# Attention of one pair overlapped with the projection of the pair two ahead, on one Trainium2 core

## The chip, the core and the metric

The program runs on one core of one Trainium2 chip. Its engines run at the same time, each from its own in-order queue, and wait for one another through semaphores: TensorE (PE: matmuls and transposes, results into eight PSUM banks), VectorE (DVE), ScalarE (ACT), GpSimd (POOL) and SyncE (SP, which here issues transfers). The metric is the device time of one execution in microseconds. The kernel before was timed three times: 257.49, 258.16 and 259.16 us, median 258.16 us.

## The reference, cut to what matters

`x` has 16 sequences of 128 positions and 256 channels; everything is float32. `ada` makes six vectors a sequence out of `cond`.

```
x = x + attn(_ln(x) * (scale1 + 1) + shift1) * gamma1
x = x + (gelu(fc1(_ln(x) * (scale2 + 1) + shift2)) @ Wfc2.T + bfc2) * gamma2
attn: qkv = xin @ Wqkv.T + bias                         # 16 heads of 16 channels
      qn  = q / |q| * sm_head ;  kn = k / |k|           # norm over 16 channels
      p   = softmax(qn @ kn.T + mask) ; o = p @ v
      return o @ Wproj.T + bproj
```

## The kernel before, in words

The 16 sequences are eight pairs; a pair is one body of the attention phase (bodies 0 to 7; bodies 2 to 5 are one loop for DVE, 1 to 5 for PE, and the code calls a body's kind its `stage`). Then the MLP runs over the same pairs. Each float32 operand of a big product is split into a high and a low part (`split_xm`, `qk_high`/`qk_low`, `o_high`/`o_low`), and three products (high-high, high-low, low-high) are added in PSUM (`split_steps`).

For one pair the chain is: `normalise` (x minus its mean, over its deviation; into `xhat`), `transposes` on PE into bank `b_t`, `modulate` on ACT, `split_xm` on DVE, `qk` and `v` on PE (queries and keys of sequence b into bank `b_qk[b]`, values into `b_t`), `squares` on ACT, `norm_sums` and `norms` on DVE (a reciprocal square root of ten small dependent operations, each waiting for the one ahead through the semaphore `chain`), `qk_norm` on DVE, `qk_transposes` on PE, `qk_high` on ACT, `qk_low` on DVE. Then for each sequence b: `scores` (`b_s`, four banks), `exps` on ACT, `values` (into `b_pv`), `values_out` on ACT, `value_transposes`, `divide` on DVE, `o_transposes`, `o_high` on ACT, `o_low` on DVE, and for both `proj`, `proj_out` on DVE and `residual` on POOL.

A head has 16 channels, so one product of `scores` contracts over 32 rows of the array (two heads, one masked), in one of four row groups r; its result goes to bank `b_s[r]`. `scores(at, b, half)` takes two row groups at a time, 12 matmuls of 256 columns, and there are four such blocks in a body.

In body `at` the pair `at + 1` is projected (`after`), and the last part of pair `at - 1` is finished (`before`). The transposed queries and keys go back into `b_qk`, the bank that held the projection, so the next `qk` has to wait until `qk_low` has read them. Nothing is scheduled by a planner: each engine's order is the order in which its block of the code writes its calls, and every wait is written by hand (`Flow.wait`). Stage 2 and 3 (bodies 6 and 7) already take the first `fc1` blocks of the MLP between their attention steps. A warm-up of `WARM` matmuls on a tile of ones opens PE's queue. The large loads are issued by SP in the order in which they stand in its block.

Of the kernel before, what the change touches and what calls it, by code (L numbers as in the profile page):

```python
# [17 lines left out]
P = 128  # L18
# [6 lines left out]
WARM = 9  # L25
# [3 lines left out]
QUADS = 4  # L29
# [52 lines left out]
def block_kernel(nc, x, cols, rows, bada_rows, consts, maskT, wadaT, wqkvT, wprojT, wfc1T, wfc2T, out):  # L82
# [4 lines left out]
    with ExitStack() as ctx:  # L87
# [141 lines left out]
        def _(sp):  # L229
# [12 lines left out]
            load_x(2)  # L242
            sp.dma_start(wada[:, :, 0:2 * C], wada_in[:, :, 0:2 * C]).then_inc(l_gada, 16)
            sp.dma_start(bada_row[:, :], bada_rows.partition_broadcast(B)).then_inc(l_bada, 16)
            sp.dma_start(wp_raw[:, :, :], wprojT.rearrange("(k p) n -> p k n", p=P)).then_inc(l_proj, 16)
# [28 lines left out]
        def _(act):  # L274
# [4 lines left out]
            def modulate(at, n, t, ready):  # L279

                t.wait(act, at)
                for k in range(KT):
                    for b in range(2):
                        one_b = bass.ds(at.times(2, b), 1)
                        half = slice(b * P, (b + 1) * P)
                        last = nc.scalar.activation(xm[:, k, half], b_t[:, k * TOK + b * P:k * TOK + (b + 1) * P], ACT.Identity,  # L286
                                                    scale=mod[:, 2 * n, k, one_b], bias=mod[:, 2 * n + 1, k, one_b])
# [58 lines left out]
            def part_high(at):  # L346
# [3 lines left out]
                part = bass.ds(at.times(W_PART, -2 * W_PART), W_PART)  # L350
# [3 lines left out]
            def body(at, general, stage, split=False):  # L354

                after = at.ahead(1)
                exps(at, 0, 0, general)
                if stage < 3:
                    squares(after, 0)
                    if split:  # L360
                        part_high(at)
                    squares(after, 1)
                if 0 < stage < 3:
                    o_high(at.ahead(-1), 1)
                exps(at, 0, 1, general)
                if stage < 3:
                    v_out(after)
                else:
                    o_high(at.ahead(-1), 1)
                values_out(at, 0)  # L370
                if stage == 1:
                    modulate(at.ahead(2), 0, t_done, xm_ready)
                exps(at, 1, 0, general)
                if stage == 1:
                    qk_high(after, 0)
                exps(at, 1, 1, general)
                o_high(at, 0)
                if stage in (0, 2):
                    qk_high(after, 0)
                if stage == 0:  # L380
                    modulate(at.ahead(2), 0, t_done, xm_ready)
                if stage < 3:
                    qk_high(after, 1)
                else:
                    gelus(zero(), (0, 1))
                values_out(at, 1)
                if stage == 3:
                    gelus(zero(), (2,))
                    modulate(zero(1), 1, m_t, m_xm)
                    gelus(zero(), (3,))  # L390
                    o_high(at, 1)
                if stage == 2:
                    modulate(zero(), 1, m_t, m_xm)

            def phase1(general):
                body(zero(), general, 0)
                body(zero(1), general, 1)
                with act.Fori(2, NPAIR - 2) as i:
                    body(At(i, 0), general, 1, split=True)
                body(zero(NPAIR - 2), general, 2)  # L400
# [23 lines left out]
            def phases(general):  # L424
                squares(zero(), 0)
                squares(zero(), 1)
                v_out(zero())
                act.wait_ge(l_proj, 16)
                nc.scalar.activation(wp_hi[:, :, :], wp_raw[:, :, :], ACT.Copy).then_inc(s_wphi, 1)
                for b in range(2):  # L430
                    qk_high(zero(), b)
                modulate(zero(1), 0, t_done, xm_ready)
# [15 lines left out]
        def _(pool):  # L448
# [3 lines left out]
            def normalise(at):  # L452
# [5 lines left out]
                centred.wait(pool, at.ahead(-2))  # L458
# [40 lines left out]
            def body(at, general, stage):  # L499
                if 0 < stage < 2:  # L500
                    normalise(at.ahead(2))
                if general:
                    maxima(at, 0)
                if stage == 0:
                    pool.wait_ge(s_rstd1, 1)
                    normalise(at.ahead(2))
                if stage < 3:
                    v_pad(at.ahead(1), 0)
                if general:
                    maxima(at, 1)  # L510
                if stage > 0:
                    residual(at.ahead(-1), 0, y_ready, g_ready, x1_ready)
                if stage < 3:
                    v_pad(at.ahead(1), 1)
                if stage == 1:
                    part = bass.ds(at.times(W_PART, -2 * W_PART), W_PART)
                    for n, (raw, hi, lo) in enumerate(w_split):
                        w_hi_part.wait(pool, at, n - 3)
                        sub(lo[:, part], raw[:, part], hi[:, part]).then_inc(w_lo_part.sem, 1)

            def phase1(general):
# [4 lines left out]
                pool.wait_ge(s_rstd1, 2)  # L526
# [715 lines left out]
```

## Time and profile before

| what | us |
|---|---|
| median of three runs | 258.16 |
| the profiled execution's own time | 257.34 |
| its span from first to last instruction | 255.53 |
| PE busy | 231.8 (91%) |
| DVE busy | 185.7 (73%) |
| ACT busy | 137.9 (54%) |
| POOL busy | 101.7 (40%) |

The profiled execution is taken as a yardstick: its own time is 1.81 us more than its span and 0.82 us less than the median of the three runs. A busy PE is not a PE at its peak, since the record of a matmul includes the time in which it only drains while the next one streams; how long a block of matmuls holds PE is read from the start of its first matmul to the start of the next block. Line numbers (L988) are those of the code above.

### The profile page before, as it was taken

The page shows a single profiled execution, that of the slowest core. Times are in us where ns is not written, and L with a number is a line of the kernel's source. Part 1 is how long each engine was busy: PE and PEld are TensorE (multiplying, and loading weights), DVE is VectorE, ACT ScalarE, POOL GpSimd, SP SyncE. Part 2 cuts the span into 40 slices and gives each one's busy share as a digit, 9 for nine tenths or more (in the row PEclk, how much of TensorE's full clock was granted, in tenths as well). Part 3 has the DMA queues.
Part 4 walks back from the last instruction along what each step waited for, and adds up shares of the span by engine and source line. Part 5 has one row for each costly group of instructions (what it writes and reads, how often), then busy time and mean ns, then how long its engine had stood idle before and what let it go on. Part 6 is the DMA issues. An engine that isn't in the chain of part 4 may idle for free.

```text
span 255.5 us, 6179 instructions
## 1 busy us (share of the span) xinstructions
PE 231.8 (91%) x2239; PEld 207.1 (81%) x2239; DVE 185.7 (73%) x495; ACT 137.9 (54%) x311; POOL 101.7 (40%) x95
## 2 busy tenths in 40 slices
PE   3787599799999999999999979999999999999993
PEld 3674387587788776887877868999999999999993
DVE  4638987969786996978969734768865669956475
ACT  2412737658777696786956848654524243443400
POOL 2224004501814718438172402173535526180753
PEclk9999979799999999999999999999999999999999
DMA  6998053000000000000007100000101010101002
GB/s 226 316 358 281 3 188 147 3 0 3 1 0 0 0 0 0 0 0 0 0 0 285 51 0 4 0 3 0 44 0 41 0 41 0 42 0 41 28 19 85
DMA packets 8804, 14.10 MB, mean 55 GB/s; under 512 B 672, under 2 KB 6720, under 8 KB 8656
## 3 DMA queue, kind: packets, MB, share of 16 engines
q1 hardware_dynamic: 8224, 13.25, 14.8%
q10 hardware_dynamic: 560, 0.62, 0.8%
q8 instruction: 9, 0.15, 0.2%
q14 instruction: 11, 0.09, 0.1%
HBM read 11.73 MB, written 2.13 MB: 54 GB/s over the span
## 4 chain that ended last, share of the span: by engine, by line
PE 57%; DVE 18%; ACT 10%; issue 6%; POOL 5%; DMA 2%; ACTq 1%; DVEq 0%; POOLq 0%
PE bank L942 43%; PE bank L988 4%; ACT xm L286 3%; PE bank L1003 3%; ACT wada L318 3%; POOL xs L481 3%; POOL wq_raw L479 3%; PE bank L932 3%; DMA wada<-in_wadaT 2%; ACT qm_hi L307 2%; PE bank L1017 2%; PE bank L1105 1%; DVE wq_raw L740 1%; DVE qkn L707 1%; DVE bn L636 1%
## 5 line engine op out<-in xcount | busy, mean ns | idle before, releaser
L342 ACT ACTIVATE prob<-bank,col 128x256 f32<-128x256 f32 x64 | 26.8, 474 | 45.1 <-PE bank L942 45.1
L450 POOL TENSOR_TENSOR hid_lo<-prob,hid_hi 128x512 fp32r<-128x512 f32 x16 | 20.9, 1324 | 46.3 <-DVE hid_hi L855 46.3
L479 POOL TENSOR_TENSOR wq_raw<-wq_raw,gam 128x512 f32<-128x512 f32 x15 | 20.0, 1335 | 45.6 <-DVE wq_raw L740 45.6
L942 PE MATMUL bank<-xm_hi,w_hi 128*128 128x256 f32 x128 | 36.4, 285 | 1.4 <-DVE xm_lo L685 1.4
L942 PE MATMUL bank<-w_hi,hid_hi 128*128 128x256 f32 x128 | 36.2, 283 | 0.0
L942 PE MATMUL bank<-xm_lo,w_hi 128*128 128x256 f32 x128 | 36.1, 282 | 0.0
L942 PE MATMUL bank<-xm_hi,w_lo 128*128 128x256 f32 x128 | 36.1, 282 | 0.0
L942 PE MATMUL bank<-w_hi,hid_lo 128*128 128x256 f32 x128 | 35.8, 279 | 0.0
L942 PE MATMUL bank<-w_lo,hid_hi 128*128 128x256 f32 x128 | 35.7, 279 | 0.0
L942 PE MATMUL bank<-wq_hi,xm_hi 128*128 128x512 f32 (+1 forms) x64 | 25.5, 398 | 5.0 <-DVE xm_lo L685 2.5
L286 ACT ACTIVATE xm<-bank,mod 128x128 f32<-128x128 f32 x64 | 24.2, 472 | 4.1 <-PE bank L932 3.7
L855 DVE CAST hid_hi<-prob 128x512 fp32r<-128x512 f32 x32 | 16.0, 519 | 14.3 <-PE bank L942 12.8
L942 PEld LDWEIGHTS bank<-xm_hi,w_hi 128*128 128x128 f32 x128 | 24.1, 188 | 1.8 <-issue 1.8
L942 PEld LDWEIGHTS bank<-xm_hi,w_lo 128*128 128x128 f32 x128 | 24.1, 188 | 0.0
L942 PEld LDWEIGHTS bank<-xm_lo,w_hi 128*128 128x128 f32 x128 | 24.1, 188 | 0.0
L942 PEld LDWEIGHTS bank<-w_lo,hid_hi 128*128 128x128 f32 x128 | 24.0, 188 | 0.0
L942 PEld LDWEIGHTS bank<-w_hi,hid_hi 128*128 128x128 f32 x128 | 24.0, 188 | 0.0
L942 PEld LDWEIGHTS bank<-w_hi,hid_lo 128*128 128x128 f32 x128 | 24.0, 188 | 0.0
L942 PE MATMUL bank<-wq_lo,xm_hi 128*128 128x512 f32 (+1 forms) x64 | 23.2, 363 | 0.0
L942 PE MATMUL bank<-wq_hi,xm_lo 128*128 128x512 f32 (+1 forms) x64 | 23.1, 362 | 0.0
L468 POOL TENSOR_TENSOR vm<-vst,row 128x256 f32<-128x256 f32 x16 | 11.8, 740 | 28.3 <-PE bank L1003 22.0
L988 PE MATMUL bank<-qm_hi,kn_hi 32*128 32x256 f32 x128 | 21.0, 328 | 1.9 <-DVE qm_lo L718 1.9
(128 smaller groups left out, 603.4 us busy)
## 6 DMA issues: line engine op xcount, KB each, us to landing
gam<-gammas_scratch SPq DMA_DIRECT2D x4, 512.0 KB, 5.4
gam<-gammas_scratch SPq DMA_DIRECT2D x1, 2048.0 KB, 7.9
out<-xs SPq DMA_DIRECT2D x7, 256.0 KB, 2.2
xs<-in_x SPq DMA_DIRECT2D x3, 512.0 KB, 9.3
wada<-in_wadaT SPq DMA_DIRECT2D x2, 512.0 KB, 9.0
w_raw<-in_wfc1T SPq DMA_DIRECT2D x1, 1024.0 KB, 11.4
gam<-in_wfc2T SPq DMA_DIRECT2D x1, 1024.0 KB, 12.0
xs<-in_x SPq DMA_DIRECT2D x2, 256.0 KB, 5.0
```

The costliest lines, as they stand in the source:

```text
L286: last = nc.scalar.activation(xm[:, k, half], b_t[:, k * TOK + b * P:k * TOK + (b + 1) * P], ACT.Identity, scale=mod[:, 2 * n, k, one_b], ...
L318: nc.scalar.activation(prob[b][:, r, :], b_s[r][:, :], ACT.Exp).then_inc(p_ready.sem, 1)
L342: last = nc.scalar.activation(hid[:, n, :], b_h[u][:, t * TOK:(t + 1) * TOK], ACT.Gelu_apprx_tanh, bias=col[:, COL_B1 + n:COL_B1 + n + 1])
L450: return nc.gpsimd.tensor_tensor(dst, whole, hi.bitcast(f32), ALU.subtract)
L468: nc.gpsimd.tensor_tensor(vm[:, b, :, 0:D], vst[:, b, :].rearrange("p (h d) -> p h d", d=D), row[:, ROW_VB:ROW_VB + C].rearrange("p (h d) ...
L479: nc.gpsimd.tensor_tensor(yg[:, :, :], yb[:, :, :], gam[g][:, two, :], ALU.mult).then_inc(gated.sem, 1)
L481: nc.gpsimd.tensor_tensor(x1[:, two, :], x1[:, two, :], yg[:, :, :], ALU.add).then_inc(done.sem, 1)
L855: nc.vector.tensor_copy(hid_hi[:, two, :], hid[:, two, :]).then_inc(h_hi.sem, 1)
L932: last = nc.tensor.transpose(b_t[:, k * TOK + b * P:k * TOK + (b + 1) * P], xhat[:, b, k * P:(k + 1) * P], ident)
L942: last = nc.tensor.matmul(dst, a, w, start=start and n == 0, stop=stop and n == len(steps) - 1)
L988: last = nc.tensor.matmul(b_s[r][:, t * TOK:(t + 1) * TOK], k_part[rows32, t, ts], q_part[rows32, t, :, ts], start=(n == 0), stop=(n == 2))
L1003: last = nc.tensor.matmul(b_pv[32 * r:32 * r + 32, c * P:(c + 1) * P], vm[:, b, CQ * r + c, :], prob[b][:, r, c * P:(c + 1) * P], start=Tr ...
```

## The change: what it does

**Scores.** `scores(at, b)` issues all four row groups in each step, so there are two blocks of 24 matmuls in a body and not four of 12. **Depth.** The projection `qk` in body `at` is that of pair `at + 2`, in `b_qk`; the transposed queries and keys of pair `at + 1` go into the score banks `b_s[0]` and `b_s[1]` after the exponentials have emptied these, so `qk` waits for `qk_norm` of the pair ahead (`qkn_ready`) and no more for `qk_low`. `v` of pair `at + 1` stays in body `at`, and `split_xm(at + 2)` waits for it (`v_done`), as `xm_hi` and `xm_lo` exist once. `transposes` and `modulate` run for pair `at + 3`. **End.** A stage 1.5 (body 5) prepares the MLP's first pair, body 6 its second, and `fc1` blocks 0 and 1 move from body 7 to body 6. **Opening.** Pair 1 is normalised, transposed (into `b_s[1]`), modulated and projected before body 0; pair 1's deviation is computed in a chain of its own; 18 warm-up matmuls stand at the start and 20 more ahead of the first `qk`, where there were 9; on SP two loads of `wada` and `bada_row` pass ahead of a part of x.

```diff
@@ tensor engine: scores, transposes, projection
-                    qk_ready.wait(pe, at.ahead(-1), b + 1)
+                    qkn_ready.wait(pe, at.ahead(-1), b + 1)
...
+                if not at.first():
+                    p_ready.wait(pe, at.ahead(-1), QUADS + b + 1)
...
-                    last = nc.tensor.transpose(b_qk[b][:, n * P:(n + 1) * P], qkn[:, b, n * P:(n + 1) * P], ident)
+                    last = nc.tensor.transpose(b_s[b][:, n * P:(n + 1) * P], qkn[:, b, n * P:(n + 1) * P], ident)
...
-                        for r in quads:
+                        for r in range(QUADS):
@@ tensor engine: body (stage 1 in both)
+                scores(at, 0)
+                if stage > 0:
+                    value_transposes(before, 1)
...
+                if stage < 3:
                     v(after)
+                if stage > 0:
                     o_transposes(before, 1)
...
+                scores(at, 1)
...
                 values(at, 0)
+                if 0 < stage < 3:
                     vst_ready.wait(pe, after)
                     for b in range(2):
                         proj(before, b)
                 if stage < 3:
+                    for b in range(2):
+                        qk_transposes(after, b)
...
+                value_transposes(at, 0)
+                if stage < 2:
+                    qk(at.ahead(2), 0)
...
+                o_transposes(at, 0)
...
+                    transposes(at.ahead(3), xhat_ready, t_done, (y_ready, before))
...
+                if stage < 2:
+                    qk(at.ahead(2), 1)
...
+                values(at, 1)
@@ vector engine: body
+                if stage < 3:
+                    link(norm_sums(after, 1))
...
+                    factors = {0: (0, 4, 8), 0.5: (0, 8, B), 1.5: (1, 0, 8), 2: (1, 8, 10)}.get(stage)
+                    norms(None, factors, s_rstd1 if stage < 1 else None, (lambda: o_low(before, 1)) if stage > 0 else None)
...
+                    if stage > 0:
+                        v_done.wait(dve, after)
                     split_xm(at.ahead(2), xm_ready, xm_hi_ready, xm_lo_ready)
```

The start of a loop body on PE, before: `qm` and `kn` are the split queries and keys, `wq` the projection's weights, `xm` the modulated input.

```order
L79 ISA [waits qk_ready]
L988 MATMUL bank<-qm_hi,kn_hi 128x256 [waits p_ready]
L988 MATMUL bank<-qm_hi,kn_hi 128x256
L988 MATMUL bank<-qm_lo,kn_hi 128x256 x2
L988 MATMUL bank<-qm_hi,kn_lo 128x256 x2
...
L942 MATMUL bank<-wq_hi,xm_hi 128x512 [waits qk_ready,xm_lo_ready,xm_hi_ready]
```

The same place now (`pvs` is the copy of the values' product of the pair before):

```order
L79 REGISTER_ALU [waits qk_ready]
L995 MATMUL bank<-qm_hi,kn_hi 128x256 [waits p_ready]
L995 MATMUL bank<-qm_hi,kn_hi 128x256 x3
L995 MATMUL bank<-qm_lo,kn_hi 128x256 x4
L995 MATMUL bank<-qm_hi,kn_lo 128x256 x4
...
L1018 MATMUL bank<-cst,pvs 128x128 [waits pvs_ready]
```

A step of scores has four matmuls and had two, and what follows it is a transposition and no longer the projection of the next pair.

The second half of a loop body on DVE, before, from the normalised queries and keys (`qkn`) on:

```order
L707 TENSOR_TENSOR qkn<-bank,rn 128x512
L726 RECIPROCAL rden<-bank 128x16 [waits pvt_done]
L727 TENSOR_TENSOR o<-bank,rden 128x4x4x16 [waits chain]
L683 CAST xm_hi<-xm 128x512 [waits xm_ready]
L685 TENSOR_TENSOR xm_lo<-xm,xm_hi 128x512 [waits xm_hi_ready]
L716 TENSOR_TENSOR kn_lo<-bank,kn_hi 128x2x128 [waits qk_hi_ready]
L718 SCALAR_TENSOR_TENSOR qm_lo<-bank,cst,qm_hi 128x2x128 x2
L733 TENSOR_TENSOR o_lo<-bank,o_hi 128x2x128 [waits o_hi_ready]
L740 TENSOR_TENSOR wq_raw<-bank,row 128x512 [waits g_ready,proj_done]
```

The same place now:

```order
L707 TENSOR_TENSOR qkn<-bank,rn 128x512
L682 CAST xm_hi<-xm 128x512 [waits xm_ready,v_done]
L684 TENSOR_TENSOR xm_lo<-xm,xm_hi 128x512 [waits xm_hi_ready]
L740 TENSOR_TENSOR wq_raw<-bank,row 128x512 [waits g_ready,proj_done]
L726 RECIPROCAL rden<-bank 128x16 [waits pvt_done]
L727 TENSOR_TENSOR o<-bank,rden 128x4x4x16 [waits chain]
L716 TENSOR_TENSOR kn_lo<-bank,kn_hi 128x2x128 [waits qk_hi_ready]
L718 SCALAR_TENSOR_TENSOR qm_lo<-bank,cst,qm_hi 128x2x128 x2
L733 TENSOR_TENSOR o_lo<-bank,o_hi 128x2x128 [waits o_hi_ready]
```

The split of `xm` (now that of the pair two ahead) comes ahead of the division (`rden`, `o`) and takes on a wait for `v`; the output of the projection (`wq_raw`) moves ahead of the division too.

## Rows read from the trace of the kernel before

**Rows 1.** Windows: opening, body 0, body 3, body 7, MLP; busy time and counts by engine.

```profile
0.00:29.19 29.19, 18.84 (x89) 14.97 (x89) 18.70 (x73) 9.41 (x21) 7.97 (x15) 1.00 0.77 259
29.19:46.16 16.97, 14.61 (x156) 11.78 (x157) 13.94 (x51) 10.58 (x25) 3.37 (x4) 0.90 0.35 127
96.59:112.93 16.34, 15.34 (x178) 12.66 (x174) 13.39 (x35) 12.44 (x27) 8.53 (x9) 1.00 0.00 0
145.40:161.56 16.16, 14.76 (x189) 13.30 (x189) 8.29 (x17) 11.16 (x24) 4.72 (x5) 1.00 0.01 3
161.56:255.50 93.94, 89.98 (x764) 89.78 (x762) 63.99 (x129) 34.42 (x87) 42.88 (x32) 1.00 0.07 23
```

The columns are: window, its length, busy time (instructions) of PE, PE weight load, DVE, ACT, POOL, then PE's granted clock, DMA share, GB/s.

**Rows 2.** Timeline, PE, a loop body: start, us, operation [idle before <-releaser].

```profile
90.00 0.39 PE L988 MATMUL bank<-qm_hi,kn_hi 32*128 32x256 f32 x2
90.90 0.66 PE L1011 MATMUL bank<-cst,pvs 128*128 128x128 f32 x4
95.58 1.08 PE L1003 MATMUL bank<-wada,vm 128*32 128x128 f32 x32 [0.39 <-DVE o_lo L733]
97.50 0.51 PE L942 MATMUL bank<-wq_hi,xm_hi 128*128 128x512 f32 x1
99.12 0.60 PE L1011 MATMUL bank<-cst,pvs 128*128 128x128 f32 x4
101.84 0.44 PE L1017 MATMUL bank<-cst,o 128*128 128x128 f32 x2 [0.62 <-DVE o L727]
```

**Rows 3.** Timeline, PE, start of body 7, where two half blocks of scores are adjacent.

```profile
145.98 0.28 PE L988 MATMUL bank<-qm_lo,kn_hi 32*128 32x256 f32 x4
146.09 0.28 PE L988 MATMUL bank<-qm_hi,kn_lo 32*128 32x256 f32 x4
148.72 0.36 PE L942 MATMUL bank<-xm_hi,w_hi 128*128 128x256 f32 x1 [1.40 <-DVE xm_lo L685]
```

**Rows 4.** Timeline, DVE, the same loop body as rows 2.

```profile
88.21 0.23 DVE L623 TENSOR_TENSOR nt<-rn 128x64 f32<-128x64 f32 x1
89.51 0.23 DVE L630 SCALAR_TENSOR_TENSOR nt<-nt,n 128x64 f32<-128x64 f32 x1
90.66 1.29 DVE L707 TENSOR_TENSOR qkn<-bank,rn 128x512 f32<-128x512 f32 x2
91.87 0.25 DVE L726 RECIPROCAL rden<-bank 128x16 f32<-128x16 f32 x1
92.49 0.42 DVE L683 CAST xm_hi<-xm 128x512 fp32r<-128x512 f32 x1
92.94 0.69 DVE L685 TENSOR_TENSOR xm_lo<-xm,xm_hi 128x512 fp32r<-128x512 f32 x1
99.23 0.75 DVE L636 BATCH_NORM_STATS2 bn<-xs 128x6 f32 x2 [1.65 <-POOL xs L481]
101.07 0.26 DVE L726 RECIPROCAL rden<-bank 128x16 f32<-128x16 f32 x1
101.71 0.68 DVE L689 TENSOR_REDUCE n<-sq 128x32 f32<-128x512 f32 x1
```

**Rows 5.** Timeline, ACT, the same body: the squares.

```profile
101.26 0.60 ACT L292 ACTIVATE sq<-bank 128x512 f32<-128x512 f32 x1 [0.31 <-PE bank L960]
```

**Rows 6.** Timeline, opening and start of body 1.

```profile
4.01 2.18 PE L1111 MATMUL bank<-ones 128*128 128x128 f32 x9 [4.01 <-DVE ones L789]
13.71 0.76 PE L942 MATMUL bank<-wq_hi,xm_hi 128*128 128x512 f32 x1 [2.54 <-DVE xm_lo L685]
22.44 1.25 DVE L626 SCALAR_TENSOR_TENSOR nt<-nt 128x64 f32<-128x64 f32 x1
25.34 1.29 DVE L707 TENSOR_TENSOR qkn<-bank,rn 128x512 f32<-128x512 f32 x2
29.19 0.38 PE L988 MATMUL bank<-qm_hi,kn_hi 32*128 32x256 f32 x2 [1.21 <-DVE qm_lo L718]
46.68 1.41 DVE L685 TENSOR_TENSOR xm_lo<-xm,xm_hi 128x512 fp32r<-128x512 f32 x1
```

More of the change, by code:

```diff
@@ L24 @@
 W_PARTS = 4
-WARM = 9
+WARM = (18, 20)
 W_PART = HID * KT // W_PARTS
@@ L354, in body @@
             def body(at, general, stage, split=False):
-                after = at.ahead(1)
+                after, before = at.ahead(1), at.ahead(-1)
                 exps(at, 0, 0, general)
[L358 to L362, printed above, removed]
+                if stage == 3:
+                    o_high(before, 1)
+                exps(at, 0, 1, general)
                 if 0 < stage < 3:
-                    o_high(at.ahead(-1), 1)
@@ L386, in body @@
+                if stage < 2:
+                    squares(at.ahead(2), 0)
+                if stage < 1.5:
+                    modulate(at.ahead(3), 0, t_done, xm_ready)
+                elif stage < 3:
+                    modulate(zero(0 if stage == 1.5 else 1), 1, m_t, m_xm)
+                if stage < 2:
+                    squares(at.ahead(2), 1)
+                if stage == 3:
+                    gelus(zero(), (1, 2))
+                if split:
+                    part_high(at)
                 values_out(at, 1)
@@ L689, in norm_sums, with norms @@
                 return nc.vector.tensor_reduce(n2[:, b, :], sq[:, b, :].rearrange("p (h d) -> p h d", d=D), AX.X, ALU.add)
-            def norms(last, beside=None, beside_ready=None):
-                link(last)
+            def norms(last, beside=None, beside_ready=None, between=None):
+                if last is not None:
+                    link(last)
                 flat = [a[:, :, :].rearrange("p b h -> p (b h)") for a in (n2, rn)]
@@ L767, in body @@
                 elif stage == 2:
+                    v_done.wait(dve, after)
+                    split_xm(zero(), m_xm, m_hi, m_lo)
+                if stage > 0:
+                    proj_out(before)
+                divide(at, 0)
+                if stage == 1.5:
                     normalise2(zero())
-                elif stage == 3:
+                elif stage == 2:
                     normalise2(zero(1))
-                if 0 < stage < 2:
+                if stage < 3:
                     qk_low(after, 0)
@@ L1107, in ada, with dummies @@
                 last.then_inc(done, 1)
+            def dummies(n, bank):
+                for _ in range(n):
+                    nc.tensor.matmul(bank[:, 0:P], ones[:, :], ones[:, :], start=True, stop=True)
             pe.wait_ge(s_warm, 1)
-            for n in range(WARM):
-                nc.tensor.matmul(b_s[0][:, 0:P], ones[:, :], ones[:, :], start=True, stop=True)
+            dummies(WARM[0], b_s[1])
             pe.wait_ge(l_ada, 16)
```

230 lines of the change are left out of this document (104 added, 126 removed).

## The prediction

> **What bounds the kernel now.** I read the windows by body first [rows 1]. There the reader sees three kernels in one: an opening of 29.19 us in which PE is busy 18.84; eight attention bodies of about 16.3 us; and the MLP, 93.94 us in which PE hardly rests. In a loop body (96.59 to 112.93, 16.34 us) PE is busy 15.34, DVE 13.39, ACT 12.44 and POOL 8.53. So PE sets a body's length, but DVE is only 2 us behind. The timeline of PE then shows how little PE waits there [rows 2]: 0.62 us ahead of the transposition of `o` and 0.39 ahead of `values`, both for DVE; the rest, 16.34 - 1.01 = 15.33 us, is work. Whatever shortens the body has to shorten PE's own stream, and the limit after that is DVE's. The change leaves the MLP's stream from 161.56 on as it was (same blocks, same order), so its 93.94 us are carried over.
>
> **Scores.** A half block of 12 matmuls holds PE from 90.00 to 90.90, 0.90 us [rows 2]: six steps of two row groups, an entry and an exit. A block of 24 has the same six steps with four groups each. What a step of four costs is seen in the trace of before: at the start of body 7 two half blocks are adjacent, overlap, and make steps of four matmuls, and two of these start at 145.98 and 146.09, 0.11 us apart [rows 3]. Six steps in a half block of 0.90 us leave no more than that for a step of two. So a block of 24 costs 0.9 us, a body's scores 1.8 and not 3.6, and PE's need in a loop body falls from 15.33 to **13.5 us**.
>
> The Trainium skill, "TensorE: Matmul & The Clock Gate" (Part 3, measured speedup), gives 3.07 times, not 4, for four row tiles. By that a block would grow by about 0.2 us and the sum by about 3 us; the row of four-matmul steps is this kernel's own and shows none of it.
>
> **The loop body's second limit.** With 1.8 us off PE, the question is which chain closes. The new order makes one: the last `qk` matmul of pair at+2, its square, its sum on DVE, then all that DVE does in its order until it splits the next pair's input, then PE's next `qk`. Its pieces: the square 0.60 [rows 5] and some 0.1 of matmul drain, 0.7; the sum 0.7 [rows 4]; the statistics of a finished pair, 99.23 to 101.07, 1.84; `divide`, 101.07 to 101.71, 0.64; the norms, ten dependent operations at (89.51 - 88.21) / 5 = 0.26, 2.6; `o_low`, not in the rows, taken as half of `xm_lo`'s 0.69, 0.35; `qk_norm`, 90.66 to 91.87, 1.2; the split, 92.49 to 92.94 and 0.69 more, 1.15; `qk` of the first sequence, 97.50 to 99.12, 1.6; two short sets of transposes (six in all), 0.9 by the transposition of four in rows 2; `qk` of the second, 1.6. Sum 13.3 us, just under PE's 13.5. But POOL has moved: its `normalise` now starts after `v_pad`, which waits for `values`, so it runs while DVE splits. Where the two met in body 1, `xm_lo` took 1.41 us and not 0.69 [rows 6, 4]: 0.7 more. The chain is then 14.0, and with a few waits of 0.05 that back-to-back rows don't show **14.2 us**. I take that; the ends are 13.5 (PE's need, no meeting) and 15.3 (below). In it PE's old waits are gone, because `divide` of the pair before now stands ahead of the norms and has `v` to cover it.
>
> Bodies 1, 5 and 6 have a second reciprocal root interleaved with the norms: between 0 and 8 x 0.26 = 2.1, taken as 0.7, since each of its operations is smaller and sits in the other's gap. Body 1 has the statistics of four sequences of x where the later ones have those of a finished pair, about alike. Bodies 1 to 6: 6 x 14.2 + 3 x 0.7 = 87.3. In body 6 two `fc1` blocks stand where `qk` stood, a few tenths less.
>
> **Body 7** was 16.16 us [rows 1], of which 1.40 a wait for `xm_lo` [rows 3]. It loses two `fc1` blocks (12 matmuls of 256 columns each, 0.12 apart like the score steps: 1.4 each), some 1.3 of scores (less than 1.8, since two half blocks overlap there already) and one set of transposes (0.6): need 16.16 - 1.40 - 2.8 - 1.3 - 0.6 = 10.1. But with the filler gone the softmax of the last pair shows: scores 1.0, four exponentials (each like the square, 0.6) with a copy among them 2.9, the second scores 1.0, four exponentials with the copy of the values 3, `fc1` 1.4, transposes, division and `o` transposes 1.4, `fc1` 1.4, `values` 1.0 and the copy of it 0.7, some of it beside each other: **13.4**, between 10.1 and 16.2.
>
> **Opening and body 0.** The warm-up: nine matmuls took 2.18 us [rows 6], so 18 take 4.4 from about 1 us on, and lie under the wait for `wada`. The 20 ahead of `qk` fall into the 2.54 us in which PE waited before its first `qk` [rows 6]: at 0.24 each they take 4.8 and end 2.3 late, at twice that pace in time; both stay in the range. The setup of DVE moved ahead of the first load costs nothing, DVE waits there. The loads that pass ahead of a part of x delay something that is read some 15 us later.
>
> DVE's chain: pair 0's norms lost their second root, and with it operations stretched up to 1.25 us [rows 6] beside POOL's work; pair 1's root and `normalise`, some 2.5 us, go ahead, into a time in which DVE waited for the squares. I put `qk_norm` at 22.0 us and not 25.34, -3.3 (between -0.5 and -4.5). Behind it DVE then has pair 1's split and `modulation` ahead of `qk_low`, and PE pair 1's `qk` (twice 1.6 [rows 2], more at 1.2 GHz) ahead of the first scores: these at 27.9, between 27 and 30, where they were at 29.19 [rows 6].
>
> Body 0 is DVE's alone, with the durations above: sums and the gate row 2.0, statistics 1.8, norms with a second root 3.3, `qk_norm` 1.2, `normalise` 0.7, statistics 1.8, the split after ACT's `modulate` 2.2, `divide` and one `qk_low` 1.8, then PE's `qk`, `values` and transposes 3.5: 18.3, against 16.97 before. Body 1 starts at **46.2**, by chance where it did (29.19 + 16.97 = 46.16), but with pair 2 already projected. Ends 44 and 49: by this layout PE waits there for over 2 us at a time, and in the old body 0 the mean granted clock was 0.90 [rows 1], a stretch at 1.2 GHz after waits for `qm_lo` and `xm_hi`.
>
> **Sum.** 46.2 + 87.3 + 13.4 + 93.94 = 240.8 us of span, 14.7 less than 255.53. The profiled execution's own time was 1.81 above its span, and the median 0.82 above that: 243.4, so **243 us**.
>
> **Rivals.**
> *DVE sets the body* (0.18). For it: 13.39 us busy in 16.34, and its order now waits for `v_done`, `sq_ready` and `proj_done`, each with the whole queue behind it. If two of its present waits of about 1 us in a body (1.65 for the residual is one, [rows 4]) stay, the body is 13.4 + 1.9 = 15.3, six bodies add 6.6: 250. Against: the residual now has 2 us to spare by the chain above. The Trainium skill, "TensorEngine Tiling (Array Packing)" (PSUM Bottleneck), says that packed matmuls may leave the copies out of PSUM as the bound; by that rule this case, 250, would be the likelier one.
> *PE sets the body* (0.14): POOL and DVE miss each other and the opening gains 1.5 more: 243.4 - 6 x 0.7 - 1.5 = 237.7.
> *Four row groups gain nothing* (0.03): PE's need stays 15.3, bodies 15.7, 243.4 + 7 x 1.5 = 254. Rows 3 speak against.
> *Slower: the clock falls in every body* (0.04). In body 0 the mean of 0.90 over 16.97 us is 1.7 us lost at 1.2 GHz, behind PE waits of over 1 us [rows 1, 6]. In the new body PE waits twice, after `v` and ahead of `values`, about 0.7 us together by my layout. Should these be over 1 us each, and the clock fall twice a body, that costs 3.4 us a body, 24 in seven: 267. It decides from 2.2 us a body on, as seven times that is the gain. Against: with waits of 0.62 and 0.39 the loop's clock stays 1.00 [rows 1, 2].
>
> **Numbers.** My forecast has 0.60 and reaches from 239 to 247 (body 13.8 to 14.8, opening and body 0 by 2). With the two middle rivals the range is **237 to 251**; outside are the last two, and tails of the others. A measurement of this kernel can tell about 1%, 2.6 us, from no change (its three runs lie within 0.65%). Faster by over 1%: 0.60 + 0.18 + 0.14, most of the 0.03 and little of the rest, 0.93; within 1%: 0.03; slower: 0.04.
>
> **What would show it.** Right: the first scores of two successive loop bodies 14.2 us apart (13.5: PE alone; 15.3: DVE); a block of 24 score matmuls 0.9 us long with steps of four 0.12 apart; `qk_norm` of pair 0 at 22 and body 1 from 46; body 7 of 13.4; from its end to the end of the program 93.9. Wrong: score steps of 0.2 or more; a granted clock under 1.00 in the loop; a DVE wait for `v_done` or the residual of more than 1 us in each body; an MLP that waits at its start, because its first pair's halves come late.

## The result, and the profile after

The changed kernel takes **255.06 us** (median of six runs, 252.89 to 255.50), the kernel before 258.35 in the runs beside it: ratio 0.9845, 95% interval 0.9815 to 0.9875. The forecast was 243.0, with a range of 237 to 251. The sign was right; of the 15 us forecast 3.3 came. The profiled execution took 253.13 us with a span of 251.0; the layout had a span of 240.8.

The windows of the changed kernel, cut at the first score block of each body (columns as in [rows 1]): opening, bodies 0, 3, 4, 5 and 7, MLP.

```profile
0.00:30.12 30.12, 27.23 (x134) 23.13 (x134) 21.60 (x78) 11.11 (x24) 7.06 (x15) 1.00 0.76 251
30.12:50.21 20.09, 14.45 (x161) 11.99 (x161) 16.79 (x60) 12.30 (x28) 3.88 (x4) 0.83 0.30 107
80.17:95.80 15.63, 13.24 (x178) 11.18 (x174) 14.08 (x34) 11.87 (x28) 8.58 (x8) 1.00 0.00 1
95.80:111.46 15.66, 13.29 (x179) 11.19 (x176) 14.09 (x34) 11.89 (x28) 8.57 (x8) 1.00 0.00 0
111.46:127.47 16.01, 13.04 (x179) 11.13 (x175) 15.00 (x46) 12.07 (x27) 6.55 (x6) 1.00 0.33 133
142.47:157.10 14.63, 10.78 (x166) 9.05 (x163) 4.96 (x11) 10.48 (x21) 3.27 (x3) 1.00 0.01 3
157.10:251.00 93.90, 89.84 (x762) 89.64 (x761) 63.20 (x127) 32.61 (x83) 42.80 (x32) 0.99 0.07 23
```

PE did lose its work: 13.29 us busy in body 4, where it was 15.34 [rows 1]. But the body went only from 16.34 to 15.66. The bound has moved to other engines: DVE is now busier than PE, 14.09 us, 0.70 more than before, for the same operations (the count of 35 holds one that both edges of its window cut). Some operations have therefore grown. The MLP takes what it took, 93.90.

PE's timeline in body 4 (start, us, operation [idle before <- releaser]):

```profile
95.80 0.39 PE L995 MATMUL bank<-qm_hi,kn_hi 32*128 32x256 f32 x4
96.38 0.28 PE L995 MATMUL bank<-qm_lo,kn_hi 32*128 32x256 f32 x4
96.50 0.28 PE L995 MATMUL bank<-qm_hi,kn_lo 32*128 32x256 f32 x4
97.38 0.66 PE L1018 MATMUL bank<-cst,pvs 128*128 128x128 f32 x4 [0.60 <-ACT pvs L326]
99.89 0.44 PE L1024 MATMUL bank<-cst,o 128*128 128x128 f32 x2 [0.42 <-DVE o L727]
101.80 1.08 PE L1010 MATMUL bank<-prob,vm 128*32 128x128 f32 x32 [0.56 <-DVE o_lo L733]
106.59 0.47 PE L948 MATMUL bank<-wq_hi,xm_hi 128*128 128x512 f32 x1 [0.78 <-issue]
```

The steps of four score matmuls are 0.12 us apart, as foreseen. Against that stand four waits of 2.36 us in all, where there were two of 1.01 [rows 2]. The last, put down to issue, ends just after `xm_lo` ends on DVE.

DVE's timeline in the same body:

```profile
95.83 0.69 DVE L688 TENSOR_REDUCE n<-sq 128x32 f32<-128x512 f32 x1 [0.24 <-ACT sq L292]
98.07 1.01 DVE L640 COPY stat<-aggr 128x4 f32 x1
99.11 0.26 DVE L726 RECIPROCAL rden<-bank 128x16 f32<-128x16 f32 x1
102.56 1.29 DVE L707 TENSOR_TENSOR qkn<-bank,rn 128x512 f32<-128x512 f32 x2
103.77 1.23 DVE L682 CAST xm_hi<-xm 128x512 fp32r<-128x512 f32 x1
105.03 1.45 DVE L684 TENSOR_TENSOR xm_lo<-xm,xm_hi 128x512 fp32r<-128x512 f32 x1
107.01 0.24 DVE L726 RECIPROCAL rden<-bank 128x16 f32<-128x16 f32 x1
111.47 0.69 DVE L688 TENSOR_REDUCE n<-sq 128x32 f32<-128x512 f32 x1 [0.24 <-ACT sq L292]
```

And POOL's:

```profile
96.54 1.27 POOL L450 TENSOR_TENSOR w_lo<-w_raw,w_hi  x1 [2.02 <-ACT w_hi L352]
97.77 1.28 POOL L450 TENSOR_TENSOR w_lo<-gam,w_hi  x1
103.68 1.04 POOL L456 TENSOR_TENSOR xhat<-xs,stat 128x512 f32 x1
104.90 1.04 POOL L459 TENSOR_TENSOR xhat<-xhat,rstd 128x512 f32<-128x512 f32 x1 [0.18 <-POOL xhat L456]
```

Read the two side by side (`xhat` is POOL's `normalise`, `w_lo` its subtraction that makes the low half of a part of the MLP's weights). `xm_hi` took 0.42 in [rows 4] and takes 1.23 here: it starts 0.09 after POOL's first `normalise` operation and ends 0.28 after it. `xm_lo`, 0.69 there, takes 1.45: it starts 0.13 after POOL's second operation and ends 0.54 after that. Each operation of the split lasts until a whole operation of POOL is over. The COPY of the statistics, 0.17 where POOL is idle (e14, 93.79), takes 1.01 and ends at 99.08, just after POOL's weight subtraction (99.05).

### The profile page after: what moved, and what is told of

Read it like the earlier page. It is cut to its first block, busy times and chain, and to the rows that moved or that the text cites. A ratio compares the mean times of both kernels' runs of the same rounds, so it can differ in the third digit from the quotient of the medians.

```text
span 251.0 us, 6240 instructions
## 1 busy us (share of the span) xinstructions
PE 220.9 (88%) x2268; PEld 201.2 (80%) x2268; DVE 190.3 (76%) x506; ACT 135.5 (54%) x311; POOL 99.5 (40%) x93
## 2 busy tenths in 40 slices
DMA packets 8805, 14.12 MB, mean 56 GB/s; under 512 B 672, under 2 KB 6720, under 8 KB 8656
## 3 DMA queue, kind: packets, MB, share of 16 engines
q1 hardware_dynamic: 8224, 13.25, 15.3%
## 4 chain that ended last, share of the span: by engine, by line
PE 61%; DVE 22%; ACT 6%; issue 6%; DMA 2%; ACTq 1%; DVEq 0%
PE bank L948 45%; PE bank L1010 4%; PE bank L981 2%; PE bank L1018 2%; DVE n L688 2%; ACT xm L286 2%; DMA wada<-in_wadaT 2%; PE bank L1116 2%; PE bank L938 2%; DVE xhat L668 2%; ACT sq L292 1%; PE bank L995 1%; PE bank L1110 1%; DVE stat L640 1%; DVE o L727 1%
## 5 line engine op out<-in xcount | busy, mean ns | idle before, releaser
L468 POOL TENSOR_TENSOR vm<-vst,row 128x256 f32<-128x256 f32 x16 | 11.8, 740 | 49.8 <-PE bank L1010 42.6
L948 PE MATMUL bank<-wq_hi,xm_hi 128*128 128x512 f32 (+1 forms) x64 | 24.3, 380 | 6.1 <-issue 3.6
L948 PE MATMUL bank<-wq_lo,xm_hi 128*128 128x512 f32 (+1 forms) x64 | 22.3, 349 | 0.0
L948 PE MATMUL bank<-wq_hi,xm_lo 128*128 128x512 f32 (+1 forms) x64 | 22.2, 347 | 0.0
L481 POOL TENSOR_TENSOR xs<-xs,wq_raw 128x512 f32 (+1 forms) x15 | 20.2, 1344 | 2.0 <-POOL wq_raw L479 1.4
```

The lines of the kernel that those rows point to most:

```text
L468: nc.gpsimd.tensor_tensor(vm[:, b, :, 0:D], vst[:, b, :].rearrange("p (h d) -> p h d", d=D), row[:, ROW_VB:ROW_VB + C].rearrange("p (h d) ...
L481: nc.gpsimd.tensor_tensor(x1[:, two, :], x1[:, two, :], yg[:, :, :], ALU.add).then_inc(done.sem, 1)
L948: last = nc.tensor.matmul(dst, a, w, start=start and n == 0, stop=stop and n == len(steps) - 1)
```

## The experiments

Each edit is made on the changed kernel unless another is named. "Body" is body 4 of the profiled run, from first score to first score; the last column is against the kernel before, run beside it (the changed kernel: 0.9845).

| run | edit | first scores | body 0 | body | median | ratio, 95% |
|---|---|---|---|---|---|---|
| changed | | 30.12 | 20.09 | 15.66 | 255.06 | 0.9815 to 0.9875 |
| e1 | DVE normalises | 31.74 | 19.62 | 14.65 | 253.32 | 0.9689 to 0.9811 |
| e2 | second warm-up left out | 28.82 | 20.81 | 15.64 | 253.13 | 0.9752 to 0.9814 |
| e3 | weight copy early | 30.17 | 20.11 | 14.82 | 251.43 | 0.9675 to 0.9756 |
| e4 | half score blocks | 30.21 | 20.13 | 15.70 | 257.41 | 0.9935 to 1.0004 |
| e5 | POOL normalises after the split | 31.60 | 19.58 | 14.61 | 250.81 | 0.9653 to 0.9736 |
| e6 | fillers in body 0 | 30.65 | 18.09 | 15.64 | 253.38 | 0.9770 to 0.9881 |
| e7 | e5 + e3 | 30.37 | 20.08 | 14.31 | 250.07 | 0.9628 to 0.9735 |
| e8 | e7 + e2 + e6 | 29.93 | 19.69 | 14.31 | 247.45 | 0.9501 to 0.9618 |
| e9 | e7 + e4 | 31.33 | 19.48 | 15.03 | 255.41 | 0.9820 to 0.9931 |
| e10 | e7, squares early | 30.30 | 18.47 | 14.31 | 248.00 | 0.9571 to 0.9644 |
| e11 | e8, squares early | 28.78 | 18.08 | 14.30 | 245.45 | 0.9465 to 0.9523 |
| e12 | e11 with second warm-up | 30.49 | 18.08 | 14.31 | 245.91 | 0.9493 to 0.9553 |
| e13 | e11, weight copy in pieces | 29.63 | 18.10 | 14.30 | 245.03 | 0.9461 to 0.9548 |
| e14 | statistics late | 30.68 | 20.88 | 16.44 | 257.89 | 0.9951 to 1.0005 |
| e15 | e11, statistics late | 29.93 | 19.64 | 13.63 | 245.99 | 0.9457 to 0.9534 |

### Is it the collision of POOL's normalisation with the split? (e1, e5)

```diff
 e1: POOL                            DVE, behind divide(at, 0)
-    normalise(at.ahead(3))         + t_done.wait(dve, at.ahead(2))
                                    + normalise(at.ahead(3), 0, xhat_ready)
 e5: POOL
+    if 0 < stage < 1.5: xm_lo_ready.wait(pool, at.ahead(2))
     normalise(at.ahead(3))
```

> The normalisation of x for pair at+3 is done by DVE (after the division of the first sequence) in bodies 0 to 5 and no longer by POOL, where it ran beside DVE's split. Theory (the loop body is DVE's cycle from qk to the next qk, and the split in it takes 2.72 us instead of 1.15 because each of its two operations waits out one POOL operation): the split falls to 1.2 us, the loop body from 15.6 to 14.1 to 14.3, bodies 0 to 5 together 5 to 7.5 us less. Rival, DVE's busy time bounds (14.1 of 15.6 us): DVE gets some 0.8 us more work a body, so the time stays or grows by up to 0.8 a body. Rival, PE's stream bounds: nothing changes.

> One wait more and nothing else: in bodies 1 to 4 POOL's normalisation waits until DVE has finished the split, and so runs beside DVE's work on PSUM. Theory (the two collide, each DVE operation of the split waits out one POOL operation): the split takes 1.15 us instead of 2.72, the loop body falls by 1.2 to 1.6 us to 14.1 to 14.4, the time by 4 to 6 us. Rival (the split is slow for another reason, or off the path): the split stays at 2.7 us, or falls and the body keeps its 15.6. Rival (the normalisation itself is on the path to the transposes of pair at+3): bodies grow by up to 1.5 us.

DVE in a loop body of e5, and in a second fence POOL:

```profile
102.27 0.42 DVE L684 CAST xm_hi<-xm 128x512 fp32r<-128x512 f32 x1
102.72 0.69 DVE L686 TENSOR_TENSOR xm_lo<-xm,xm_hi 128x512 fp32r<-128x512 f32 x1
103.32 0.68 DVE L742 TENSOR_TENSOR wq_raw<-bank,row 128x512 f32<-128x512 f32 x1
```

```profile
103.69 1.04 POOL L456 TENSOR_TENSOR xhat<-xs,stat 128x512 f32 x1 [1.47 <-DVE xm_lo L686]
104.91 1.04 POOL L459 TENSOR_TENSOR xhat<-xhat,rstd 128x512 f32<-128x512 f32 x1 [0.18 <-POOL xhat L456]
```

The split is back at 0.42 and 0.69, and `wq_raw`, which reads a PSUM bank, keeps its 0.68 us beside POOL. The body falls by 1.05 us, in e1, where the work went to another engine, by 1.01: both remove the meeting by different ways and get the same. In time e1 gained 1.7 us and not the 5 to 7.5 expected: in its profile the first scores come 1.6 later (see the last section), and body 1, where DVE now normalises beside POOL's residual, is 0.94 longer. In e5 the one wait, which does nothing but delay an engine, makes the kernel 4.2 us faster, within the 4 to 6 expected, with a body a little over its 14.1 to 14.4. The full 1.57 us of the split did not come back; the next runs say where the rest is.

### The copy of the weight part on ACT (e3), and both together (e7)

`part_high` copies a part of the MLP's weights into their high halves, two copies of 0.67 us, in bodies 1 to 4.

```diff
 e3: ACT
                     for b in range(2):
                         qk_high(after, b)
+                if split: part_high(at)
...
-                if split: part_high(at)
                 values_out(at, 1)
```

> In the bodies that also split the weights for the MLP, ACT's copy part_high moves from ahead of values_out to behind qk_high, where ACT waits for o anyway. Theory (PE's value transposes and the statistics behind them wait for the copy of the values, which stands behind part_high): the value transposes come 0.6 us earlier, POOL's subtractions of the same part end before DVE's statistics begin, whose COPY falls from 1.0 to 0.5 us; 0.3 to 1 us less a body in bodies 1 to 4, so 1 to 4 us in all. Rival (the path does not pass through the copy of the values): within 0.1 a body.

> The wait on POOL (normalisation behind the split) together with part_high behind qk_high on ACT. Theory: the two losses are on the same DVE cycle and add up, split 1.15 instead of 2.72 and statistics 1.5 instead of 2.35; PE's own need of 13.5 us is then what bounds: loop body 13.5 to 13.9, some 7 us less than the changed kernel. Rival (each alone already reaches the same second bound): 14.3, no better than the better of the two.

e3 gains 0.84 a body, e7 1.35, more than either and less than their sum of 1.89. In total time the interval of e7 overlaps those of e3 and e5. The body of e7 is 14.31, not the 13.5 to 13.9 expected: something else closes at 14.3. DVE and POOL in a loop body of e3 (first score 94.09):

```profile
96.35 0.17 DVE L640 COPY stat<-aggr 128x4 f32 x1
```

```profile
93.97 1.28 POOL L450 TENSOR_TENSOR w_lo<-gam,w_hi  x1
```

POOL's subtractions wait for ACT's copies. With the copies early they end ahead of the COPY of the statistics, and this falls from 1.01 to 0.17: 0.84, the whole gain. So this is a meeting of POOL and DVE too, the second half of e3's theory. The first half, the copy of the values (`pvs`), is not what counted: PE's transposition of it did wait 0.60 behind the weight copies (the row at 97.38), but it had ended at 98.04, 1.1 us ahead of the division, which started 0.03 after the COPY.

### Do four row groups free PE? (e4, e9)

```diff
-                scores(at, 0)                      # 24 matmuls, four row groups a step
+                scores(at, 0, 0)                   # 12 matmuls, two row groups a step
                 ...value_transposes(before, 1)
+                scores(at, 0, 1)
```

(the second sequence likewise, around `values(at, 0)`)

> Scores again in four blocks of 12 matmuls, two row groups in a step, everything else as in the changed kernel. It adds 1.8 us of PE a body. Theory (DVE's cycle sets the body and PE waits 2.4 us in it): PE's waits take up a large part, the loop body grows by 0.4 to 1.0 us, the time by 3 to 8. Rival, PE's stream sets the body: +1.8 a body, +13 to 14 in all. Rival, the score blocks were never what counted: no change.

> Scores in four blocks of two row groups again, on the kernel of e7 (normalisation behind the split, part_high early; loop body 14.3). Theory (scores of four row groups do free 1.8 us of PE a body, but in the changed kernel DVE's cycle of 15.6 hid this; PE's need is 13.5 us with them and 15.3 without): the loop body grows to 15.1 to 15.4, by 0.8 to 1.1, where the same edit cost 0.04 to 0.23 in the changed kernel; the time by 6 to 8 us. Rival (the row groups free next to nothing of PE): the body stays within 0.3 of 14.3. Rival (PE already sets the body of e7): the full 1.8 us a body, 16.1.

Loop bodies of e4, then of e9, then of e15 (below), in windows:

```profile
96.83:112.53 15.70, 14.93 (x180) 12.73 (x176) 14.09 (x34) 12.09 (x28) 8.58 (x8) 1.00 0.00 0
```

```profile
80.65:95.70 15.05, 14.73 (x178) 12.72 (x175) 11.86 (x35) 12.08 (x28) 8.54 (x9) 1.00 0.00 0
```

```profile
77.60:91.23 13.63, 12.98 (x179) 11.10 (x175) 11.55 (x35) 12.10 (x29) 8.58 (x9) 1.00 0.00 0
```

Half blocks add 1.64 us of PE to body 4 (14.93 for 13.29) and 0.04 us to its length: PE's waits shrink by as much. In e9, on the kernel of e7, the same edit adds 1.58 us of PE (14.73 for 13.15) and costs 0.72 of length (15.03 for 14.31). So the packed scores do free some 1.6 us of PE, and in the changed kernel next to nothing of it reaches the end of a loop body. What e4 loses in time, 2.4 us, lies mostly in bodies 1, 5 and 6 (0.58, 0.49 and 0.75 longer). Both came out under what was expected of them, 3 to 8 us and 6 to 8 (5.3).

### Opening and body 0 (e2, e6, e8)

```diff
 e2:
-WARM = (18, 20)
+WARM = (18, 0)
 e6: PE, body 0 only
                 values(at, 0)
+                vst_ready.wait(pe, after); dummies(18, b_t)
                 ...qk_transposes, transposes, value_transposes(at, 0)
+                dummies(20, b_qk[0])
                 qk(at.ahead(2), 0)
```

> The 20 warm-up matmuls ahead of the first qk are left out (the 18 at the start stay). Theory: they held the first qk from about 13.7 to 15.4 us; it starts at 13.7 again, the clock is granted in full at about the same time as now (17.9), and body 0 starts 0.8 to 1.7 us earlier. Rival, the warm-up pays for itself by the clock: full speed comes later by more than 1 us, and the first scores stay at 30.1 or come later.

> In body 0 PE's two long waits (5.2 to 7.7 and 11.1 to 13.7 us after its start) are filled with 18 and 20 matmuls on the tile of ones into free banks. Theory (body 0 lost time because the granted clock fell to 0.5 twice, 6.8 us in all, and PE's qk, transposes and values ran at half rate there): the clock stays 1.0 through body 0, its 20.1 us become 18.5 to 19, the time 1 to 1.7 us less. Rival (body 0 is DVE's alone): clock 1.0, body 0 within 0.4 us. Rival (the fillers do not hold the clock, or run late and block PE): no gain, or up to 1 us lost.

Rows of PE's timeline of the changed kernel in the opening and in body 0, then that of e2, then body 0 of e6 in windows:

```profile
11.07 4.53 PE L1116 MATMUL bank<-ones 128*128 128x128 f32 x20
15.39 0.73 PE L948 MATMUL bank<-wq_hi,xm_hi 128*128 128x512 f32 x1
37.79 1.71 PE L981 MATMUL bank<-cst,qkn 128*128 128x128 f32 x8 [2.50 <-DVE qkn L707]
43.77 0.47 PE L948 MATMUL bank<-wq_hi,xm_hi 128*128 128x512 f32 x1 [2.56 <-DVE xm_hi L682]
47.20 0.63 PE L948 MATMUL bank<-wq_lo,xm_hi 128*128 128x512 f32 x1
```

```profile
13.78 0.76 PE L948 MATMUL bank<-wq_hi,xm_hi 128*128 128x512 f32 x1 [2.54 <-DVE xm_lo L684]
```

```profile
30.65:48.74 18.09, 16.11 (x201) 13.87 (x200) 15.24 (x56) 12.06 (x28) 3.90 (x4) 1.00 0.35 119
```

The second warm-up holds the first `qk` until 15.39; without it this starts at 13.78 and the first scores 1.30 earlier. That is one profile each, but the eleven profiles with it (30.70 on average) and the five without (29.42) lie as far apart. The time fell by 1.9, though body 0 of the profile took 0.7 longer at a clock of 0.75. PE in body 0 waits 2.5 us twice, and its `qk` matmul takes 0.63 at 47.20 where 0.39 is usual: the granted clock of the body's window is 0.83, and a stretch behind the first wait has 0.50, 1.2 GHz:

```profile
38.40:41.70 3.30, 2.81 (x13) 2.41 (x12) 2.27 (x10) 3.21 (x10) 1.12 (x2) 0.50 0.16 62
```

With the waits filled, the clock is 1.00 and body 0 takes 18.09, 2.0 less. The fillers do not always hold it: e11, e12 and e13 have 1.00 and 18.1 with them, e8 and e15 0.91 and 19.7, and e10 reached 18.47 without any (0.91). In total time e6 can't be told from the changed kernel (the intervals overlap); e8 takes both edits and e7's together.

> The wait on POOL, part_high early, no warm-up ahead of the first qk, and the fillers in body 0. Theory: loop body 13.5 to 13.9, first scores at 28.8, body 0 18.5 to 19.5: 244 to 246 us. Rival (the parts do not add up): not below the best of the others by more than 0.5 us.

e8 took 247.45, 2.6 us below e7, with the intervals just apart: the parts add up, but the 244 to 246 expected was missed, since the loop body stayed at 14.3 and the profiled body 0, 19.69, was not cured.

### What closes at 14.3? (e10 to e15)

```diff
 e10: ACT                                            e13: ACT, on e11
-    modulate(at.ahead(3), ...)                           exps(at, 1, 0, general)
+    modulate(at.ahead(3), ..., parts=(0,))          +    part_high(at, w_split[:1])
     squares(at.ahead(2), 1)                              values_out(at, 0)
+    modulate(at.ahead(3), ..., parts=(1,))               ...qk_high
                                                     -    part_high(at, w_split)
                                                     +    part_high(at, w_split[1:])
 e14, e15: DVE, bodies 2 to 4
-    link(stats(at.ahead(-2), 1))
     divide(before, 1)
     ...norms, qk_norm, split_xm
+    link(stats(at.ahead(-2), 1))
     proj_out(before)
```

> On the kernel of e7, ACT does the second half of the modulation behind the squares of the second sequence and no longer ahead of them. Theory (the loop body of 14.3 is still DVE's cycle, which goes through these squares; they wait 0.4 us for the modulation): squares and the sum behind them come 0.4 us earlier, the loop body is 13.9 to 14.0, bodies 1 to 5 together 1.5 to 2 us less. Rival (PE or another chain sets the 14.3): within 0.1 a body, or slower by up to 0.3 since the copy of the values comes later.

> The kernel of e8 (no warm-up ahead of the first qk, fillers in body 0) with the squares of e10. Theory: 1.5 to 2 us less than e8's 247.45: 245.5 to 246. Rival: no more than 0.5 us less.

> As e11, with the 20 warm-up matmuls ahead of the first qk kept. Theory (they only hold the first qk 1.7 us longer and do not bring full speed earlier): 0.5 to 1.7 us slower than e11. Rival (they fix the time at which full speed is granted): as fast as e11 or faster, and with a smaller spread.

> The kernel of e11 with ACT's copy of the weight part in two pieces: one ahead of the first copy of the values, one behind qk_high, so that only one stands ahead of o_high. Theory (in e10 and e11 the loop body stays at 14.3 because DVE's cycle waits 0.75 us for o_high at o_low, and o_high waits behind both pieces; PE's own need is 13.5): o_low waits 0.1 to 0.3, the loop body is 13.5 to 13.8, the time 1 to 2 us below e11's 245.45. Rival (the 14.3 is PE's need, and the one body of 13.5 in e10 an exception): bodies stay at 14.2 to 14.3. Rival (the first piece delays the values' copy and with it another chain): no gain or a loss of up to 0.5 a body.

> On the changed kernel, DVE's statistics of the finished pair move from ahead of the division to behind the split, in bodies 2 to 4 (nothing else; POOL's normalisation still runs beside the split). Theory (the body is DVE's cycle from the squares through sum, statistics, division, norms, qk_norm and split to PE's qk): the 2.3 us of the statistics leave the part ahead of the split; behind it they cost where DVE waited 0.7 for PE; the loop body falls from 15.6 to 14.0 to 14.6, in three bodies 3 to 5 us less. Rival (DVE's busy time of 14.1 bounds, wherever the statistics stand): 15.3 to 15.7.

> The same edit on the kernel of e11, whose bodies 3 and 4 take 14.3. e13 had shown that the wait for o_high was not the reason. Theory (the rest is still the cycle: squares, sum, statistics with a COPY that waits out POOL's v_pad, division, then o_low ahead of PE's values, and from there 8.8 us of PE without a wait): divisions come 1.5 us earlier, bodies 2 to 4 take PE's need, 13.5 us; 1.5 to 2.4 us below e11. Rival (DVE's own work of 12.9 us with its links is too near, and the division of the first sequence now comes late): 14.0 to 14.6, no gain.

e10's theory missed for bodies 3 and 4: they stay at 14.31, though body 2 falls to 13.53 and body 5 by 0.71. e11 gains 2.0 on e8, the amount expected (the intervals just overlap), but in the profiled runs through the opening, body 0 and bodies 2 and 5, not through each body; e12 is 0.46 above it with intervals that overlap, so the second warm-up costs at most a little. e13's theory fell too: DVE's wait for `o_hi` shrank by 0.4 and the body did not move. What closes is seen in the trace of e11, DVE in body 4 and POOL from body 3 on:

```profile
91.05 0.68 DVE L647 COPY stat<-aggr 128x4 f32 x1
96.87 0.69 DVE L691 TENSOR_TENSOR xm_lo<-xm,xm_hi 128x512 fp32r<-128x512 f32 x1
```

```profile
83.55 1.04 POOL L461 TENSOR_TENSOR xhat<-xs,stat 128x512 f32 x1 [1.48 <-DVE xm_lo L691]
90.96 0.74 POOL L473 TENSOR_TENSOR vm<-vst,row 128x256 f32<-128x256 f32 x1
97.85 1.04 POOL L461 TENSOR_TENSOR xhat<-xs,stat 128x512 f32 x1 [1.47 <-DVE xm_lo L691]
```

POOL's normalisation, which since e5 waits for `xm_lo`, is followed on POOL by the residual, the weight subtractions and `v_pad` (`vm`) with no wait but 0.18 twice: 8.15 us from 83.55 to 91.70. The COPY ends 0.03 behind `v_pad`; from there DVE works without a wait through division, norms, `qk_norm` and split to 97.56, 5.83 us; 0.29 later POOL starts again. Together that is 14.30, the body. What e10 brought forward the COPY gave back: it took 0.35 in e7 and 0.69 in e10. e15 bears this out: it takes the COPY off this cycle (0.17, behind the split), and the bodies 3 and 4 take 13.63. So the rest was again a meeting with POOL, on a cycle that e5's own wait had closed, and not PE's work. No run shortened POOL's queue alone. But e15 is no faster than e11 in time: the three bodies give 1.1 us, and its profiled body 0 lost 1.6 to the clock (0.91).

e14 shows the limit of this. The same move in the changed kernel made a body 0.78 longer, against the theory. DVE after that move, and PE:

```profile
82.26 0.69 DVE L688 TENSOR_REDUCE n<-sq 128x32 f32<-128x512 f32 x1 [0.24 <-ACT sq L292]
84.57 0.26 DVE L726 RECIPROCAL rden<-bank 128x16 f32<-128x16 f32 x1 [1.62 <-PE bank L1021]
```

```profile
83.81 0.66 PE L1021 MATMUL bank<-cst,pvs 128*128 128x128 f32 x4 [0.59 <-ACT pvs L326]
```

Where the statistics had stood, DVE now waits 1.62 us for the transposed values, which wait for `pvs` behind ACT's weight copies. In the changed kernel the statistics thus cost only what they exceeded this second path by: the division came at 99.11, the transposition had ended at 98.04, 1.1 us. Behind the split they cost more: they take 1.5 there (92.50 to 94.00), and PE then waits 0.94 for the later division. Two operations of the norms also met POOL's subtraction and `v_pad` after the move (0.35 and 0.65 us, 0.18 and 0.19 before it). In e15 the weight copies were already out of the way.

**The fastest** are e11 and e13, 245.45 and 245.03, which the intervals don't separate: 5% below the kernel before, 4% below the changed one.

## Why the prediction missed

Span forecast and measured, in us:

| part | forecast | measured | difference |
|---|---|---|---|
| first scores | 27.9 | 30.12 | +2.2 |
| body 0 | 18.3 | 20.09 | +1.8 |
| body 1 | 14.9 | 14.48 | -0.4 |
| bodies 2 to 4 | 42.6 | 46.77 | +4.2 |
| body 5 | 14.9 | 16.01 | +1.1 |
| body 6 | 14.9 | 15.00 | +0.1 |
| body 7 | 13.4 | 14.63 | +1.2 |
| MLP | 93.94 | 93.90 | 0 |

The span is 10.2 us over the layout: 4.2 in bodies 2 to 4, 4.0 in the opening and body 0, 2.3 in bodies 5 and 7. Another 1.4 lies in what was added to the span: the profiled run's own time was 2.1 above it and the median 1.9 above that, where 1.81 and 0.82 had been taken.

**The loop body, the failed step.** The second limit was the right one in kind, DVE's cycle, and it was 14.2 in the sum and 15.65 in the kernel. Its pieces in body 4 (forecast): `qk` to sum 1.02 (0.7), sum with its link 0.93 (0.7), statistics 2.35 (1.84), division 0.64 (0.64), norms and `o_low` 2.81 (2.95), `qk_norm` 1.21 (1.2), split 2.72 (1.15 and 0.7), a gap of 0.1, `qk` 1.6 (1.6), transposes 0.58 (0.9), `qk` 1.68 (1.6). Most of the miss is one term: the meeting of POOL and the split was foreseen and charged **once, 0.7 for `xm_lo`, where each of the two operations met one of POOL's**, 1.57. The row it was priced by [rows 6] showed one meeting; in the new order POOL's pair of operations starts with DVE's pair. The second term is the statistics, 1.84 in the forecast and 2.35 in the kernel: that price came from a body in which their COPY already waited for POOL, 0.50 us, and it now takes 1.01. The kernel before shows that meeting and one more:

```profile
87.10 1.07 DVE L622 TENSOR_SCALAR rn<-n 128x64 int32<-128x64 int32 x1
100.54 0.50 DVE L641 COPY stat<-aggr 128x4 f32 x1
```

```profile
87.08 1.04 POOL L459 TENSOR_TENSOR xhat<-xhat,rstd 128x512 f32<-128x512 f32 x1 [0.19 <-POOL xhat L456]
99.71 1.30 POOL L450 TENSOR_TENSOR w_lo<-w_raw,w_hi  x1
```

An operation of the norms that takes 0.19 in the changed kernel took 1.07 there, to 0.05 after POOL's normalisation. The change moved the meetings from the norms to the split; that DVE pays for them stood in the trace. e5 and e1 show the first term (1.05 and 1.01 us of body length), e3 the second (0.84), and e7 0.30 for it where the first is gone. Two things the sum did not have at all: the path to the COPY through ACT's weight copies and POOL's subtractions, and the second squares behind ACT's modulation (`qk` to sum and the sum took 0.5 more, about what the norms, the transposes and the small waits took less).

The Trainium skill, "SBUF — State Buffer" (Who interferes with whom), says that VectorE and GpSimd share one pair of SBUF ports, which is held for a whole instruction: a VectorE copy or cast in a two-port mode is fully blocked behind a GpSimd instruction, an operation with two SBUF inputs behind one that reads SBUF, and a reduction never is. The trace agrees: the cast, the subtraction and the COPY end 0.03 to 0.54 us after POOL's operation, while the operation on PSUM kept its 0.68 (e5) and two BATCH_NORM_STATS2 of the statistics their 0.75 beside POOL's subtraction (96.76 in body 4; 0.74 in e14 at 92.50, with POOL idle).

**Scores and PE's need.** Right in size: steps of four 0.12 us apart; a body's PE work falls by some 1.6 with them, 1.8 in the forecast (14.93 in e4, 13.29 without its edit). PE's need was put at 13.5 and is nearer 13.0: the bodies of 13.53 and 13.63 still hold 0.55 to 0.65 of waits. The figure of 3.07 times from the Trainium skill, "TensorE: Matmul & The Clock Gate" (Part 3), would have made a block of 24 longer than a half block by 0.2; they hold PE 0.93 (77.60 to 78.53 in e15) and 0.90 [rows 2], so these rows don't bear that out.

**Opening.** Its chosen value took the 20 warm-up matmuls as free and had their late end, 2.3 us, only as a bound. They ended 1.7 late (15.39 for 13.71). Of the 2.2 us e2 gives back 1.3; the rest stays open.

**Body 0.** DVE's sum came out near, 18.3 for 18.09 at full clock (e6); its pieces were not compared one by one. The two PE waits of over 2 us were named as a risk of the clock, and no cost was put in: 2.0.

**Body 5.** The sum left out that DVE normalises the MLP's first pair there. And this, too, meets POOL, in the changed kernel:

```profile
122.17 2.13 DVE L668 TENSOR_SCALAR xhat<-xs,stat,rstd 128x256 f32<-128x256 f32 x2
```

```profile
122.89 1.26 POOL L481 TENSOR_TENSOR xs<-xs,wq_raw 128x512 f32<-128x512 f32 x1
```

The two take 0.73 in body 0 (38.25), where POOL is idle, and 2.14 again in body 5 of e1; PE waits 1.13 us for them. No run removed this meeting. Against that the second reciprocal root, charged with 0.7, cost nothing that shows in body 1 (14.12 to 14.26 in e8 and e11, whose loop bodies took 14.3).

**Body 7.** From first to second scores it took 4.71, forecast 3.9: two of the four exponentials stand on ACT behind `o_hi`, which waits 0.82 for PE. This is read from the trace alone, no run tried it.

**Rivals.** "DVE sets the body" came nearest, 15.3 a body and 250 (15.65 and 255.06 were measured), but not by its mechanism: no wait for `v_done` or the residual shows on DVE; it was longer operations. The Trainium skill's rule that stood beside it, "TensorEngine Tiling (Array Packing)" (PSUM Bottleneck), speaks of copies out of PSUM; in the trace those kept their durations (0.68 for `wq_raw` at 106.41), and the stretched operations read SBUF. The clock did not fall in a loop body (1.00), only in body 0.

## What to carry to other kernels

When a change moves work on GpSimd, lay its new place beside VectorE's timeline operation by operation. Charge the kinds that were stretched here (the cast and the COPY in SBUF, the subtraction of two tiles in SBUF, the normalisation) with the whole operation of GpSimd that they may wait out; then look for a place where VectorE reads PSUM, and ask which cycle the new wait closes (14.30 us here). A saving on the busiest engine is worth only the distance to the next cycle, and that cycle runs through the queues of all engines, so an instruction ahead of the wanted one counts as much as the wanted one. A term that is named as a risk with a row behind it (a clock that falls after long waits, warm-ups that end late) belongs in the sum when it has happened in the trace before.

## What the hardware showed that was not expected

The time at which PE reaches full speed varied between kernels with one and the same opening. Windows of the same stretch, in the changed kernel and in e1, whose first `qk` started 0.33 later (15.72):

```profile
18.00:20.90 2.90, 2.90 (x21) 2.65 (x19) 1.17 (x2) 1.19 (x2) 0.00 (x0) 1.00 1.05 397
```

```profile
18.00:20.90 2.90, 2.90 (x9) 2.32 (x8) 0.69 (x1) 0.60 (x1) 0.00 (x0) 1.00 1.04 395
```

PE is busy throughout in both, with 21 matmuls in one and 9 in the other, while the clock column reads 1.00 (in this stretch it can't be relied on; the durations tell: the same `qk` matmul takes 0.39 at 18.56 in the one, 0.63 at 18.60 in the other). Kernels with the same 38 warm-up matmuls had their first scores between 30.12 and 31.74 us (table), and without the second 20 they did not come later, 28.78 to 29.93. What sets the time is not shown. The spread alone moves a run by 1 us and more, about what the smaller edits were worth.
